# Twenty chunk products a pair of steps instead of twenty-one in a GRU scan

### Which function is being tuned?

```python
def cell(h, x):                       # h, x: [128, 512]; W_ih, W_hh: [512, 1536]
    gi = x @ W_ih + b_ih
    gh = h @ W_hh + b_hh
    i_r, i_z, i_n = jnp.split(gi, 3, axis=-1)
    h_r, h_z, h_n = jnp.split(gh, 3, axis=-1)
    r = jax.nn.sigmoid(i_r + h_r)
    z = jax.nn.sigmoid(i_z + h_z)
    n = jnp.tanh(i_n + r * h_n)
    h_new = (1.0 - z) * n + z * h
    return (h_new, h_new)
xs = jnp.swapaxes(inputs, 0, 1)       # 64 steps
_, hs = jax.lax.scan(cell, initial_state, xs)
return inputs + jnp.swapaxes(hs, 0, 1)
```

### Which lines change?

The 21 products of a pair become 20 others: 10 in the window ahead of the first step, 10 in the one ahead of the second (four of the latter for the next pair). Two banks in turn collect a chain x, two a chain y; ScalarE copies eight partial sums a pair out of them where it copied four, and VectorE adds or subtracts these copies in thirteen passes a pair, some of them behind the reset gate's state products and ahead of its sigmoid. The sums of input chunks are others as well, fourteen a pair, and the loads of weights for a third time at the start are gone. In each window the second product of a chain waits for the copy of the chain after its first, and one product of another chain stands between: in the first window `3`, `7`, `4`, in the second `6`, `11`, `2`. The output of a step is added later in the first step of a pair, behind the next step's reset gate. The core of the diff:

```diff
-SLOTS = 21
+SLOTS = 20
...
-FACTOR = {19: PLAIN[GATE_Z, 0], 6: PLAIN[GATE_R, 1], 2: PLAIN[GATE_R, 2]}
-EARLY = (17, 10, 12, 15, 11, 21, 16, 1, 3)
-LATE = (4, 13, 14, 20, 9, 8, 7, 5, 18)
+
+
+FACTOR = {"e1": PLAIN[GATE_R, 2], "a": PLAIN[GATE_Z, 3], "c2": PLAIN[GATE_N, 3], "b1": PLAIN[GATE_R, 3],
+          11: PLAIN[GATE_Z, 2]}
+EARLY = (6, 2, 1, 3, 7, 5, 8, 4)
+LATE = (10, "b2", "c1", "f1", "f2", 9, "e2")
 FACTOR.update({n: 12 + i for i, n in enumerate(EARLY)})
-FACTOR.update(zip(LATE, (1, 2, 3, 4, 5, 6, 7, 8, 11)))
+FACTOR.update(zip(LATE, (0, 1, 4, 5, 6, 8, 9)))
...
 
             def first_window(p, k, waits=False):
-                pe.wait_ge(chain_begun, p - 1)
-                pe.wait_ge(l_lo_ready[1], p - 1)
-                product(ps_r1, 16, waits=waits).then_inc(p16_done, 1)
-                product(ps_r0, 12, waits=waits)
-                product(ps_r0, 15, waits=waits)
-                pe.wait_ge(in_begun, 2 * p - 3)
-                product(ps_in, 11, waits=waits)
-                product(ps_in, 17, last=True, waits=waits)
-                pe.wait_ge(chain_16_kept, p - 1)
-                product(ps_r1, 1, waits=waits).then_inc(p1_done, 1)
-                pe.wait_ge(seed_z1_ready, p - 1)
-                product(ps_z1[k], 4, waits=waits)
-                product(ps_z1[k], 13, waits=waits)
-                product(ps_z0, 14, first=True, waits=waits)
-                product(ps_z0, 20, waits=waits).then_inc(first_inputs_done, 1)
-
-            def open_next(p, waits=False):
-
-                pe.wait_ge(l_lo_ready[0], p - 1)
-                product(ps_g, 3, first=True, waits=waits).then_inc(p3_done, 1)
-
-            def begin_next(p, waits=False):
-
-                pe.wait_ge(seed_r0_ready, p)
-                product(ps_r0, 2, waits=waits)
-                product(ps_r0, 6, waits=waits).then_inc(p26_done, 1)
-
-            def share_next(p, waits=False):
-
-                pe.wait_ge(p3_kept, p - 1)
-                product(ps_g, 10, waits=waits)
-                product(ps_g, 21, last=True, waits=waits).then_inc(g_done, 1)
-
-            def second_window(p, more=True, waits=False):
-                pe.wait_ge(chain_1_kept, p - 1)
-                pe.wait_ge(l_lo_ready[2], p - 1)
-                product(ps_r1, 5, waits=waits)
-                product(ps_r1, 19, waits=waits).then_inc(p519_done, 1)
-                pe.wait_ge(in_begun, 2 * p - 2)
+
+                x, a, y = ps_x[k], ps_x[1 - k], ps_y[k]
+                pe.wait_ge(x1_kept, p - 1)
+                pe.wait_ge(l_lo_ready[FIRST], p - 1)
+                product(x, 3, waits=waits).then_inc(p3_done, 1)
+                pe.wait_ge(y5_kept, p - 1)
+                product(y, 7, last=True, waits=waits)
+                pe.wait_ge(seed_r_ready, 2 * p - 1)
+                pe.wait_ge(x3_kept, p - 1)
+                product(x, 4, waits=waits).then_inc(p4_done, 1)
+                product(ps_r, "b1", waits=waits)
+                product(ps_r, "b2", waits=waits)
+                pe.wait_ge(seed_d_ready, p - 1)
+                product(ps_d, 10, waits=waits)
+                pe.wait_ge(x4_kept, p - 1)
+                product(x, 8, last=True, waits=waits)
+                pe.wait_ge(seed_in_ready, 2 * p)
+                product(ps_in, "c1", waits=waits)
+                product(ps_in, "c2", last=True, waits=waits)
+                pe.wait_ge(seed_a_ready, p - 1)
+                product(a, "a", waits=waits).then_inc(first_inputs_done, 1)
+
+            def open_y(p, k, waits=False):
+
+                pe.wait_ge(l_lo_ready[OPENS], p - 1)
+                product(ps_y[k], 6, first=True, waits=waits).then_inc(p6_done, 1)
+
+            def go_on_with_y(p, k, waits=False):
+                pe.wait_ge(y6_kept, p - 1)
+                product(ps_y[k], 2, waits=waits).then_inc(p2_done, 1)
+
+            def open_x(p, k, waits=False):
+
+                pe.wait_ge(z_ready, 2 * p - 1)
+                product(ps_x[k], 1, first=True, waits=waits)
+
+            def third_of_y(p, k, waits=False):
+                pe.wait_ge(y2_kept, p - 1)
+                return product(ps_y[k], 5, waits=waits)
+
+            def second_window(p, k, more=True, waits=False):
+
+                x, y = ps_x[k], ps_y[k]
                 if more:
-                    open_next(p + 1)
-                    begin_next(p + 1)
-                product(ps_in, 7, waits=waits)
-                product(ps_in, 9, last=True, waits=waits)
+                    open_y(p + 1, 1 - k)
+                pe.wait_ge(l_lo_ready[SECOND], p - 1)
+                product(x, 11, last=True, waits=waits)
                 if more:
-                    share_next(p + 1)
-                pe.wait_ge(chain_519_kept, p - 1)
-                product(ps_r1, 8, waits=waits)
-                product(ps_r1, 18, waits=waits).then_inc(second_inputs_done, 1)
+                    go_on_with_y(p + 1, 1 - k)
+                pe.wait_ge(y7_kept, p - 1)
+                product(y, 9, last=True, waits=waits)
+                if more:
+                    open_x(p + 1, 1 - k)
+                pe.wait_ge(seed_r_ready, 2 * p)
+                product(ps_r, "e1", waits=waits)
+                if more:
+                    third_of_y(p + 1, 1 - k)
+                product(ps_r, "e2", waits=waits)
+                pe.wait_ge(seed_in_ready, 2 * p + 1)
+                product(ps_in, "f1", waits=waits)
+                product(ps_in, "f2", last=True, waits=waits).then_inc(second_inputs_done, 1)
...
+
+            def keep_x1(p, k, first=False):
+                if first:
+                    act.wait_ge(w_lo_ready[PF[10]], 1)
+                snapshot(x1_copy, ps_x[k], x1_kept)
+
+            def keep_x3_and_x4(p, k, first=False):
+
                 act.wait_ge(p3_done, p - 1)
                 if first:
-                    act.wait_ge(w_lo_ready[PF[21]], 1)
-                copy(chain_2, ps_g[:, :]).then_inc(p3_kept, 1)
-
-            def keep_chain_16(p, first=False):
-                act.wait_ge(p16_done, p - 1)
+                    act.wait_ge(w_lo_ready[PF["b2"]], 1)
+                snapshot(x3_copy, ps_x[k], x3_kept)
+                act.wait_ge(z_ready, 2 * p)
+                seed(ps_d, BIAS_Z, seed_d_ready)
+                act.wait_ge(p4_done, p - 1)
                 if first:
-                    act.wait_ge(f_sum_ready[7], 1)
-                copy(chain_1, ps_r1[:, :]).then_inc(chain_16_kept, 1)
-
-            keep_p3(2, first=True)
-            round_piece(PF[13])
-            round_piece(PF[14])
-            new_state(2)
-
-            act.wait_ge(bias_z_ready, 1)
-            seed(ps_z1[0], BIAS_Z, seed_z1_ready)
+                    act.wait_ge(w_lo_ready[PF[7]], 1)
+                snapshot(x4_copy, ps_x[k], x4_kept)
+                seed(ps_in, BIAS_IN, seed_in_ready)
+
+
             act.wait_ge(second_inputs_done, 2)
-            round_left(1, 2, 1, 0)
-            for n in (20, 9, 8):
-                round_piece(PF[n])
-            reset_gate(3, ps_r1)
-            for n in (7, 5):
-                round_piece(PF[n])
+            act.wait_ge(w_lo_ready[PF[8]], 1)
+            snapshot(y5_copy, ps_y[0], y5_kept)
+            seed(ps_x[1], BIAS_Z, seed_a_ready, 2.0)
+            round_piece(PF["b2"])
+            round_piece(PF["c1"])
+            round_left(FIRST, 2, 1, 0)
+            reset_gate(3, ps_r)
+            seed_next_reset_gate(3)
+            round_piece(PF["f1"])
+            keep_x1(2, 0, first=True)
             new_gate(3)
-            update_gate(3, ps_z1[1])
-            keep_chain_16(2, first=True)
-            round_piece(PF[18])
+            update_gate(3, ps_d)
+            keep_x3_and_x4(2, 0, first=True)
+            round_piece(PF["f2"])
             new_state(3)
 
-            def first_step(p, turn, k, more=True):
+            def first_step(p, turn, k, more=True, first=False):
 
                 t = 2 * p
-                act.wait_ge(p1_done, p - 1)
-                copy(chain_2, ps_r1[:, :]).then_inc(chain_1_kept, 1)
                 act.wait_ge(first_inputs_done, p + 1)
-                round_left(2, p, turn, k)
-                reset_gate(t, ps_r0)
+                if first:
+                    act.wait_ge(w_lo_ready[PF["c1"]], 1)
+                snapshot(y7_copy, ps_y[k], y7_kept)
+                round_left(SECOND, p, turn, k)
+                if first:
+                    round_piece(PF[9])
+                reset_gate_of_pair(t)
                 if more:
-                    act.wait_ge(r_ready, t + 1)
-                    seed(ps_r0, BIAS_R, seed_r0_ready)
-                    round_left(0, p + 1, turn + k, 1 - k)
+                    round_left(OPENS, p + 1, turn + k, 1 - k)
+                seed_next_reset_gate(t)
+                if first:
+                    round_piece(PF["e2"])
                 new_gate(t)
-                update_gate(t, ps_z0)
-                act.wait_ge(p519_done, p - 1)
-                copy(chain_1, ps_r1[:, :]).then_inc(chain_519_kept, 1)
```

(244 more changed lines are left out.)

355 lines of the change are left out of this document (178 added, 177 removed).

### Where does the old version spend its time?

The page is one execution under the profiler, slowest core; times in us unless marked ns, Lnnn a source line. Parts: engine busy times, 40 slices in busy tenths (PEclk is TensorE's granted clock), DMA queues, the critical chain, the costliest instruction groups (busy, mean ns, idle before and its releaser), DMA issues. The chain is left out here.

```text
span 1029.7 us, 13794 instructions
## 1 busy us (share of the span) xinstructions
PE 1022.6 (99%) x4375; PEld 820.6 (80%) x4375; DVE 675.6 (66%) x1455; ACT 541.7 (53%) x1235; POOL 281.2 (27%) x463
## 2 busy tenths in 40 slices
PE   9999999999999999999999999999999999999998
PEld 6888888888888888888888888888888888888886
DVE  6898666566575666665765656666656666566675
ACT  7655455554554554555545545545455455455452
POOL 2002322323323323223233233232332332322320
PEclk9999999999999999999999999999999999999999
DMA  9330110110101101101011011011010110110100
GB/s 336 94 102 21 42 42 21 41 32 29 41 20 41 41 20 41 40 21 41 29 32 41 20 41 41 20 41 35 26 41 24 37 41 20 41 41 20 41 32 21
DMA packets 24682, 45.08 MB, mean 44 GB/s; under 512 B 2508, under 2 KB 3020, under 8 KB 24664
## 3 DMA queue, kind: packets, MB, share of 16 engines
q1 hardware_dynamic: 24352, 44.57, 13.0%
q10 hardware_dynamic: 312, 0.29, 0.1%
HBM read 28.07 MB, written 16.78 MB: 44 GB/s over the span
## 5 line engine op out<-in xcount | busy, mean ns | idle before, releaser
L750 POOL TENSOR_TENSOR l_lo<-sums,l_hi 128x256 fp32r<-128x256 f32 (+1 forms) x90 | 91.6, 1018 | 408.6 <-ACT l_hi L535 357.9
L535 ACT ACTIVATE hT<-hT_blocks 32x128 f32<-32x128 f32 x441 | 135.3, 307 | 64.2 <-DVE hT_blocks L836 59.8
L873 DVE TENSOR_TENSOR scratch<-scratch,ps_hn 128x512 f32<-128x512 f32 x64 | 44.0, 688 | 159.5 <-PE ps_hn L327 159.5
L611 ACT ACTIVATE scratch<-scratch 128x512 f32<-128x512 f32 x64 | 40.5, 632 | 179.6 <-DVE scratch L875 179.6
L844 DVE COPY hT<-hT_blocks 32x128 f32<-32x128 f32 x567 | 123.4, 218 | 8.9
L327 PE MATMUL ps_r<-w_hi,l_hi 128*128 128x512 f32 x316 | 125.5, 398 | 1.0 <-ACT w_hi L535 0.9
L327 PE MATMUL ps_r<-w_hi,l_lo 128*128 128x512 f32 x316 | 125.6, 399 | 0.0
L327 PE MATMUL ps_r<-w_lo,l_hi 128*128 128x512 f32 x316 | 125.2, 397 | 0.2 <-DVE w_lo L832 0.2
L327 PE MATMUL ps_r<-wh_hi,hT_hi 128*128 128x512 f32 x256 | 101.3, 396 | 0.1
L327 PE MATMUL ps_r<-wh_hi,hT_lo 128*128 128x512 f32 x256 | 101.3, 396 | 0.0
L327 PE MATMUL ps_hn<-wh_hi,hT_hi 128*128 128x512 f32 x256 | 101.2, 396 | 0.0
(11 more groups left out here) (130 smaller groups left out, 2165.5 us busy)
## 6 DMA issues: line engine op xcount, KB each, us to landing
x_raw<-x_t SPq DMA_DIRECT2D x63, 256.0 KB, 2.6
out_t<-out_both SPq DMA_DIRECT2D x63, 256.0 KB, 2.1
raw<-w_ih SPq DMA_DIRECT2D x11, 512.0 KB, 5.5
raw<-w_hh SPq DMA_DIRECT2D x4, 512.0 KB, 9.6
raw<-w_ih SPq DMA_DIRECT2D x6, 256.0 KB, 4.4
out_both<-w_hh SPq DMA_DIRECT2D x1, 512.0 KB, 9.9
scratch<-w_hh SPq DMA_DIRECT2D x1, 512.0 KB, 10.8
hT<-cond_t SPq DMA_DIRECT2D x1, 256.0 KB, 9.0
```

The costliest lines, as they stand in the source:

```text
L535: return nc.scalar.activation(to, what, ACT.Copy)
L611: nc.scalar.activation(n_gate, n_gate, ACT.Tanh).then_inc(n_ready, 1)
L750: return tt(to, what, hi.bitcast(f32), sub)
L873: tt(n_gate, n_gate, ps_hn[:, :], mult).then_inc(r_ghn_ready, 1)
```

### How long did it take before?

| | before |
|---|---|
| median of 3 runs | 1030.38 us (1029.86 to 1030.72) |
| profiled execution, its time | 1031.55 us |
| profiled execution, its span | 1029.7 us |
| TensorE busy | 1022.6 us, 99% |
| VectorE busy | 675.6 us, 66% |
| ScalarE busy | 541.7 us, 53% |
| GpSimd busy | 281.2 us, 27% |
| granted clock of TensorE, mean | 0.997 |

### Did it help?

The kernel needs nearly the same time, 0.23% less.

| | after |
|---|---|
| median of 13 runs | 1027.75 us (1027.34 to 1028.49) |
| kernel before, 13 runs of the same comparison | 1030.11 us (1029.86 to 1030.72) |
| ratio to before | 0.9977, 95% interval 0.9968 to 0.9985 |
| profiled execution, its time / its span | 1027.47 us / 1025.7 us |
| granted clock of TensorE, mean | 0.999 |

The account below looks back on a forecast made before the run. TensorE's products were taken as the bound: 0.70 us saved a pair less 0.53 us of new waits gives 0.17 us, or 5 us over 30 pairs. Predicted 1025 us, range 1012 to 1036 us.

Parts of the forecast that it names:

- That products bound the kernel: TensorE in the loop: busy 1022.6 of 1029.7 us with 4375 matmuls, idling on nothing, so its products set the time.
- That each copy leaves a gap of 0.24 us, twice a pair: TensorE at each chain's second product, waiting for ScalarE's copy: 1.18 us against 0.94 us of matmuls, 0.48 us a pair.
- The 0.05 us at the update gate: First step's update gate: VectorE's four passes, 3.2 us at most, against 3.0 us of products; 0 to 0.2 us more.
- That the state's chain stays hidden: State's low part, started at 511.90 and needed at 513.74: 1.8 us absorb the removed product and about 0.6 us copy delay.
- That slower would need gaps of 0.35 us and 0.2 us at the update gate: Strongest way to slower: 0.90 us lost against 0.70 saved a pair, 1036 us; chance of slower by over 0.2%: 0.26.

### Why the prediction had the sign and missed the size

**Main cause.** The removed product takes 30 x 0.70 = 21.0 us of matmuls away, and 18.4 us come back as idle time of TensorE, nearly all of it ahead of the two products that wait for ScalarE's copy of a partial sum with only one product in between: 0.32 us a pair in the first window, 0.25 us in the second, and 0.05 us at the first step's update gate. With one more product placed between product `6` of the second window and product `2`, which waits for the copy of `6`'s sum, that gap vanished and the kernel took 1020.49 instead of 1027.75 us, 7.26 us for 29 gaps of 0.25 us. With only half of the copy ahead of product `4` made in the first window, the kernel took 1021.15 us. The first of these leaves the other engines' work as it is, so it shows that the wait for the copy, and not a slower chain or another engine's load, ate the second window's share. The second shortens ScalarE's work as well; that time gained on TensorE alone counts in the first window too is shown by a run that only moved another, long met wait away from ahead of product `4` and took 1025.69 us.

**That products bound the kernel.** Right. 4285 matmuls at 0.2333 us are 1000 of the 1025.7 us of the span. VectorE's rise from 675.6 to 767.3 us of work and ScalarE's from 541.7 to 675.0 us cost next to nothing by themselves: the late starts behind the copies and at the update gate account for 18.4 of the 18.6 us that came back.

**That each copy leaves a gap of 0.24 us, twice a pair.** This is the step that failed, and it failed in size. The forecast added 0.43 us from the last matmul to the copy, 0.60 us of copy and 0.15 us to the next matmul, less 0.94 us of other matmuls. The first two terms were met to 0.01 us (in the kernel after: last matmul at 519.39, copy from 519.82 to 520.42). The third was taken from a place at the start of the kernel and holds in the first window, where product `4` came 0.15 us after the copy; in the second window product `2` came 0.05 us after it. What the sum left out is the second matmul behind a wait: it starts 0.30 to 0.34 us after the first, not 0.23. In the stream the weights of a matmul are loaded while the one ahead of it runs (519.39 both, in the kernel after). Behind a wait the first load starts only on release, the second 0.11 us after it (520.53, 520.64), and the second matmul 0.34 us after the first load, whichever engine released it. The Trainium skill, page "TensorE: Matmul & The Clock Gate", section "Step-by-step: what each phase is for", says that TensorE can pull weight loads ahead of running matmuls. The trace agrees in the stream; at a wait that the program puts ahead of a load, the load started only after the end of the copy (504.78, then 504.82). So the two gaps came to 0.32 + 0.25 = 0.57 us instead of 0.48, and of 0.70 us a pair 0.08 were left instead of 0.17. That the second window's 0.25 us met the sum was luck: a release 0.10 us shorter and a second matmul 0.10 us later than the sum had them. The 0.05 us at the update gate was picked out of 0 to 0.2 us, and that it was met is luck as well.

**Where 0.07 us of the first window's gap came from.** Ahead of product `4` stood two waits, one for the copy and one for the seeded bank of the reset gate, long met. With the latter moved behind product `4`, where its first user is, the kernel took 1025.69 us, 2.06 us less. That alone is most of what separates the outcome (2.36 us) from the forecast (5 us). It is another view of the same 0.08 us, and no further loss: with one wait the errors cancel here as they do in the second window. With the second wait in place the load followed the end of the copy by 0.11 us, and a wait instruction of 51 ns stood between; without it by 0.05 us, and none stood there. The place at the start from which the 0.15 us was read had two waits and such an instruction as well (in the kernel before, at 5.5 us). The Trainium skill, page "Perfetto Trace Analysis", section "Identifying Dependency Chains", says that an instruction that waits on several engines may get separate wait instructions ahead of it. The trace shows one at product `4`, though both of its waits are for ScalarE.

**That the state's chain stays hidden.** Right for the change, but with little to spare, and read from the wrong window. The forecast set a delay of 0.6 us in the first window against 1.84 us that the kernel before had in the second. The delay came as forecast (ScalarE's block moves began 3.73 us into the first window, before 3.10), but the first window had only 1.14 us between the start of the state's low part and its use, and 0.82 us after the change. With one product more between product `3` and product `4` the kernel took 1032.28 us, slower than without the change: ScalarE's copy, its block moves and the low part came 0.38 us later, the window became 0.32 us shorter, and TensorE waited 0.48 us a pair at the reset gate. So this order does not close the first window's gap as long as ScalarE copies product `4`'s sum ahead of its part of the transpose; other orders were not run.

**That slower would need gaps of 0.35 us and 0.2 us at the update gate.** The gaps of 0.32 and 0.25 us lay between the sum and this bound, and the net gain between 5 us and nothing. A gain that is the difference of 0.70 and 0.53 us moves by half when the second term is off by 0.09.

What stays open: the update gate's second matmul is 0.05 us late though its first is in time. The trace puts it down to VectorE's fourth pass, which ended at 500.33: the first weight load followed at 500.38, the second matmul 0.34 us later. No run took that wait away.

### What carries over to other kernels?

When an engine that bounds the kernel is made to wait for a copy of its own result, count the whole loop: last matmul to copy, copy, release to the first weight load, and from there to the second matmul; here 0.43 + 0.60 + 0.05 + 0.34 = 1.42 us. With one product in between five starts of 0.2333 us, 1.17 us, fall into it, and 0.25 us are lost; with two, eight starts, 1.87 us, and nothing is lost. Put a wait that is long met in front of its first user and not beside one that is not met. Before filling such a gap with other work, look at what the copy delays on its own engine: the same reordering took 0.7 us of the slack of the chain behind; it gave 7.26 us where that chain had 0.83 us and cost 4.5 us where it had 0.34 us.

### What did the runs show of the hardware?

- Behind an unmet wait, TensorE's first weight load started 0.05 us after the end of ScalarE's copy, its second load 0.11 us after the first, and its second matmul 0.34 us after the first load, where two starts in the stream are 0.2333 us apart. The same 0.34 us stood behind a wait for VectorE, at the update gate (500.38 to 500.72) and, with one more product between `3` and `4`, at the reset gate (530.16 to 530.50).
- A wait that had been met for 3.7 us (ScalarE had seeded the bank from 516.08 to 516.68), standing just ahead of one that had not, went with a wait instruction of 51 ns, delayed the release by 0.06 us each time and the kernel by 2.06 us over 30 pairs.
- ScalarE's pass over a bank of 128x512 took 0.60 us and over half of it 0.39 us: halving the columns took off a third of the time.
